# Outputs of the last two layers by groups of tiles inside the pairwise block, attention products in twos, and three first-layer rows per step on ScalarE

### What is the reference?

```python
# third layer; B, S, d = 4, 512, 256; xn = layernorm(x) * gamma + beta
h = xn @ W1.T                                                # 128 features
pair = relu(h[:, :, None, :] - h[:, None, :, :] + b1)        # first layer, S x S pairs
pair = relu(pair @ W2.T + b2)                                # second layer, 64 features
sim = pair @ W3.T + b3                                       # third layer, diagonal set to 0
_, top_idx = top_k(sim, 51)                                  # 51 keys for each query
q, k, v = split(xn @ Wqkv.T + bqkv)                          # 32 heads of 2
ao = softmax(q k / sqrt(2), over the 51 keys) @ v
x = x + (ao @ Wout.T + bout)
# fourth layer
x = x + (layernorm(x) @ (W * scale).T + bias)
```

### What does the change do?

`ON_SCALAR` and `ON_VECTOR` now give ScalarE three of a step's eight first-layer rows in every step (2.75 on average before) and VectorE five (5.25). The products of a tile's 51 keys are kept in pairs of keys (26 x 2, the last a padding key whose score is set to a very low value) where they were in threes (17 x 3). `second_output` and `last_layer` are gone. In their place the pairwise block, after its last step, makes the outputs of tiles 0-3, 4-7, 8-11, 12-14 and 15 as five groups, in PSUM and SBUF that the pair network has left. Residual and biases are added on TensorE by products with the identity and with a row of ones. One bfloat16 identity is no longer made at the start. `spread_out` and `scale_out` do for a group what `finish_statistics` did for all tiles.

```diff
+GROUPS = (range(0, 4), range(4, 8), range(8, 12), range(12, 15), range(15, 16))
...
-    ON_SCALAR = 3 * (((3,), (6, 7)),) + (((3,), (7,)),)
-    ON_VECTOR = 3 * (((0, 1, 2), (4, 5)),) + (((0, 1, 2), (4, 5, 6)),)
+    ON_SCALAR = (((3,), (6, 7)),)
+    ON_VECTOR = (((0, 1, 2), (4, 5)),)
     SEARCH = 3 * ROUNDS
-    THREES = KEEP // 3
-    NEAR = 13
-    WIDE = 3 * HEADS1
+    TWOS = (KEEP + 1) // 2
+    NEAR = 19
+    WIDE = 2 * HEADS1
     (ASKED, WEIGHED, SUMMED, PEAKED, SCORED, TOTALLED, USED, JOINED, INVERTED, MIXED, ATTEND) = (
-        1, 2, 4, 5, 6, 8, 11, 12, 13, 14, 15)
+        1, 3, 5, 6, 7, 9, 12, 13, 14, 15, 16)
...
-        best, at = sb("best", [P, 2, 8]), sb("at", [P, 2, 8 * ROUNDS], U32)
-        got = sb("got", [P, 2, KEEP, 2 * KW])
-        prod = sb("prod", [P, THREES, KW, 3])
-        last = k.blank[:, 0:384].rearrange("p (t e h) -> p t e h", t=THREES - NEAR, e=3)
-        rest, mixed = k.blank[:, 384:384 + HEADS1], k.blank[:, 416:416 + KW]
+        best = k.raw.wqk[:, 0:16].rearrange("p (z n) -> p z n", z=2)
+        at = k.raw.wqk[:, 16:16 + 16 * ROUNDS].bitcast(U32).rearrange("p (z n) -> p z n", z=2)
+        got = sb("got", [P, 2, 2 * TWOS, 2 * KW])
+        prod = sb("prod", [P, TWOS, KW, 2])
+        last = k.blank[:, 0:448].rearrange("p (t e h) -> p t e h", t=TWOS - NEAR, e=2)
+        rest, mixed = k.blank[:, 448:448 + HEADS1], k.raw.w1[:, 0:KW]
...
+        late_flat = unit1[:, :, :, :].rearrange("p r j s -> p (r j s)")
+        ao_t = late_flat[0:KW, 0:1024].rearrange("p (z n) -> p z n", z=2)
+        out_rows = late_flat[:, 1024:3072].rearrange("p (z t d) -> p z t d", z=2, t=TB)
+        out_xt = late_flat[:, 3072:5120].rearrange("p (z c s) -> p z c s", z=2, c=C)
+        result = late_flat[:, 5120:7168].rearrange("p (z t d) -> p z t d", z=2, t=TB)
...
-        def threes(n, lo, t0=0, t1=THREES, wide=HEADS1):
-
-            return got[:, n % 2, 3 * t0:3 * t1, lo:lo + wide].rearrange("p (t e) n -> p t e n", e=3)
+        def twos(n, lo, t0=0, t1=TWOS, wide=HEADS1):
+
+            return got[:, n % 2, 2 * t0:2 * t1, lo:lo + wide].rearrange("p (t e) n -> p t e n", e=2)
...
+            ve.wait_ge(attend, n * ATTEND + ASKED + 1)
+            ve.memset(prod[:, TWOS - 1, 0:HEADS1, 1], GONE).then_inc(attend, 1)
...
+        def score_keys(ve, n):
+            weigh_keys(ve, n)
+            for z in range(2):
+                add_dims(ve, n, z)
+            find_peak(ve, n)
+            take_peak_off(ve, n)
+
+        def mix_keys(ve, n):
+            add_up(ve, n)
+            for d in range(HD1):
+                weigh_values(ve, n, d)
+            weigh_last_values(ve, n)
+            mix_values(ve, n)
+            normalise(ve, n)
...
+        def spread_out(ve, g):
+
+            tiles, w = GROUPS[g], slice(0, len(GROUPS[g]))
+            c = {name: col[:, w] for name, col in late_cols.items()}
+            n = Tally(start=closing_before(g))
+            ve.wait_ge(out_done, g + 1)
+            for i, t in enumerate(tiles):
+                ve.bn_stats(late_stats[:, t, :], held_tile(g, i)).then_inc(closing, n.up())
+            own_stats = late_stats[:, tiles[0]:tiles[-1] + 1, :]
...
-            for n in range(TILES + 3):
...
+            for n in range(TILES):
...
-            ve.wait_ge(attend, TILES * ATTEND)
+            weigh_values(ve, TILES - 3, 1)
+            weigh_last_values(ve, TILES - 3)
+            mix_values(ve, TILES - 3)
+            normalise(ve, TILES - 3)
+            clear_diagonal(ve, TILES - 1)
+            for r in range(ROUNDS):
+                if r:
+                    drop_best(ve, TILES - 1, r - 1)
+                find_best(ve, TILES - 1, r)
+            spread_out(ve, 0)
+            scale_out(ve, 0)
+            score_keys(ve, TILES - 2)
+            spread_out(ve, 1)
+            scale_out(ve, 1)
+            mix_keys(ve, TILES - 2)
+            for g in (2, 3):
+                spread_out(ve, g)
+                scale_out(ve, g)
+            score_keys(ve, TILES - 1)
+            mix_keys(ve, TILES - 1)
+            spread_out(ve, 4)
+            scale_out(ve, 4)
...
+        def keep_ao(act, g):
+            width = len(GROUPS[g]) * P
+            act.wait_ge(ao_turned, g + 1)
+            act.wait_ge(products, 2 * END)
+            if g >= 2:
+                act.wait_ge(out_done, g - 1)
+            act.activation(ao_t[:, g % 2, 0:width], simp[0:KW, 0:width], ACT.Copy).then_inc(ao_kept, 1)
+
+        def close(act, g):
+
+            c = late_cols
+            w = slice(0, len(GROUPS[g]))
+            act.wait_ge(closing, closing_var(g))
+            act.activation(c["std"][:, w], c["var"][:, w], ACT.Sqrt).then_inc(closed, 1)
+            act.wait_ge(closing, closing_before(g + 1))
+            if g >= 2:
+                act.wait_ge(x_turned, pairs_before(g - 1))
+            for i in range(len(GROUPS[g])):
+                act.activation(out_rows[:, g % 2, i, :], held_tile(g, i), ACT.Identity, bias=c["shift"][:, i:i + 1],
+                               scale=c["rstd"][:, i:i + 1]).then_inc(rows_kept, 1)
+            if g >= 2:
+                act.wait_ge(finished, g - 1)
+            for z, pair in enumerate(pairs_in(g)):
+                act.wait_ge(x_turned, pairs_before(g) + z + 1)
+                act.activation(out_xt[:, g % 2, :, 2 * z * P:(2 * z + len(pair)) * P],
+                               simp[:, 0:C * len(pair) * P].rearrange("p (c s) -> p c s", c=C), ACT.Copy).then_inc(x_kept, 1)
+            act.wait_ge(finished, g + 1)
+            if g >= 2:
+                act.wait_ge(stored[g % 2], 16 * (g // 2))
+            for z, pair in enumerate(pairs_in(g)):
+                act.activation(result[:, g % 2, 2 * z:2 * z + len(pair), :].rearrange("p t d -> p (t d)"),
+                               held(g, z, len(pair)), ACT.Copy).then_inc(evicted, 1)
...
-            for n in range(TILES - 2, TILES):
-                weights_of_keys(act, n)
+            keep_ao(act, 0)
+            keep_ao(act, 1)
+            close(act, 0)
+            weights_of_keys(act, TILES - 2)
+            keep_ao(act, 2)
+            close(act, 1)
+            close(act, 2)
+            keep_ao(act, 3)
+            close(act, 3)
+            weights_of_keys(act, TILES - 1)
+            act.activation(late_cols["warm"][:, 0:1], late_cols["var"][:, 0:1], ACT.Sqrt)
+            keep_ao(act, 4)
+            close(act, 4)
...
+        def begin_out(pe, g, turns_of_x):
+            tiles = GROUPS[g]
+            if g >= 2:
+                pe.wait_ge(evicted, pairs_before(g - 1))
+            for z, pair in enumerate(pairs_in(g)):
+                first = tiles[0] + 2 * z
+                region = held(g, z, len(pair)).rearrange("p (t d) -> p t d", d=D)
+                pe.matmul(region, k.ident[:, :], k.x[:, first:first + len(pair), :], start=True, stop=False,
+                          skip_group_check=True)
+                pe.matmul(region, ones_row, wide_row(k.small.bout, len(pair)), start=False, stop=False,
+                          skip_group_check=True)
+            pe.wait_ge(attend, (tiles[-1] + 1) * ATTEND)
+            if g:
+                pe.wait_ge(ao_kept, g)
+            if turns_of_x:
+                pe.wait_ge(x_kept, turns_of_x)
+            for i, t in enumerate(tiles):
+                mm = pe.transpose(simp[0:KW, i * P:(i + 1) * P], k.ao[:, t, :], k.ident[:, :])
+            mm.then_inc(ao_turned, 1)
+            pe.wait_ge(ao_kept, g + 1)
+            for i in range(len(tiles)):
+                mm = pe.matmul(held_tile(g, i), ao_t[:, g % 2, i * P:(i + 1) * P], k.woutt[:, :], start=False, stop=True,
+                               skip_group_check=True)
+            mm.then_inc(out_done, 1)
+
+        def finish_out(pe, g):
+            pe.wait_ge(rows_kept, tiles_before(g + 1))
+            for z, pair in enumerate(pairs_in(g)):
+                if pairs_before(g) + z:
+                    pe.wait_ge(x_kept, pairs_before(g) + z)
+                for c in range(C):
+                    for e, i in enumerate(pair):
+                        at_part = slice((c * len(pair) + e) * P, (c * len(pair) + e + 1) * P)
+                        picked = out_rows[:, g % 2, i, :].rearrange("p (f c) -> p f c", c=C)[:, :, c]
+                        mm = pe.transpose(simp[:, at_part], picked, k.ident[:, :])
+                mm.then_inc(x_turned, 1)
+                pe.matmul(held(g, z, len(pair)).rearrange("p (t d) -> p t d", d=D), ones_row,
+                          wide_row(k.small.bias, len(pair)), start=False, stop=False, skip_group_check=True)
+                pe.wait_ge(x_kept, pairs_before(g) + z + 1)
+                for i in pair:
+                    for c in range(C):
+                        mm = pe.matmul(held_tile(g, i), out_xt[:, g % 2, c, i * P:(i + 1) * P], k.wft[:, c, :],
+                                       start=False, stop=c == C - 1, skip_group_check=True)
+            mm.then_inc(finished, 1)
...
+            pe.wait_ge(hidden, 2 * END)
```

(116 more changed lines are left out.)

72 lines of the change are left out of this document (1 added, 71 removed).

### What did one profiled run look like?

One profiled execution on the slowest core, in us unless ns is written; L12 is line 12 of the kernel. 1 busy time (PEld: TensorE's weight loads), 2 busy tenths in 40 slices (PEclk: granted clock), 3 DMA queues, 4 the chain that ended last, 5 costly groups with the idle time before them and its releaser, 6 DMA issues. The chain is left out here.

```text
span 1901.8 us, 34967 instructions
## 1 busy us (share of the span) xinstructions
PE 1619.4 (85%) x13143; PEld 681.8 (36%) x13143; DVE 1441.7 (76%) x2957; ACT 1226.5 (64%) x1709; POOL 1186.6 (62%) x1103
## 2 busy tenths in 40 slices
PE   6998688888659999999899999999999989995025
PEld 3444545666423332332332332323323323331014
DVE  5655553333379759999898999999998988997556
ACT  3655200233258789898898988988978978884011
POOL 0000067766585577777787777777787777777712
PEclk9999689999879999999999999999999999998557
DMA  7400132999722111111111111111111111111101
GB/s 274 174 1 1 36 103 102 323 335 355 229 85 72 39 51 41 46 47 46 48 45 47 47 45 47 47 48 45 47 45 45 44 50 46 46 47 51 51 13 44
DMA packets 98262, 157.35 MB, mean 83 GB/s; under 512 B 23088, under 2 KB 66224, under 8 KB 98096
## 3 DMA queue, kind: packets, MB, share of 16 engines
q0 software_dynamic: 40448, 95.49, 17.2%
q1 hardware_dynamic: 40240, 42.85, 6.7%
q10 hardware_dynamic: 17408, 16.78, 2.6%
HBM read 109.94 MB, written 45.09 MB: 82 GB/s over the span
## 5 line engine op out<-in xcount | busy, mean ns | idle before, releaser
L1072 POOL DMA_INDIRECT sgot<-kv_rows,sat x816 | 924.3, 1133 | 287.5 <-issue 245.9
L1434 PE MATMUL spre<-sunit,w2t 128*32 128x512 f32 x8192 | 942.2, 597 | 56.1 <-DVE sunit L1184 49.4
L1347 ACT ACTIVATE sunit<-spre,b 128x1024 f32<-128x1024 f32 x512 | 570.9, 1115 | 161.5 <-PE spre L1434 160.9
L1184 DVE TENSOR_SCALAR sunit<-hneg,hplus 128x512 f32<-128x512 f32 x1344 | 571.4, 490 | 17.9 <-PE spre L1434 11.7
L1434 PEld LDWEIGHTS spre<-sunit,w2t 128*32 128x32 f32 x8192 | 290.9, 110 | 659.2 <-issue 510.8
L1341 ACT ACTIVATE sunit<-hneg,hplus 128x512 f32<-128x512 f32 x704 | 482.4, 713 | 0.0
L1444 PE MATMUL ssims<-sunit,bands 128*32 128x512 f32 x2048 | 274.1, 601 | 0.4 <-ACT sunit L1347 0.4
L1219 DVE TENSOR_TENSOR sprod<-sgot,sbeside 128x3264 f32<-128x3264 f32 x16 | 76.2, 4765 | 76.3 <-DMA sgot<-kv_rows,sat 76.0
L1444 PEld LDWEIGHTS ssims<-sunit,bands 128*32 128x32 f32 x2048 | 73.1, 112 | 148.9 <-issue 147.3
L591 POOL MEMSET ebefore<- 128x128 f32 x1 | 0.2, 204 | 193.6 <-POOLq L221 193.6
L792 ACT ACTIVATE epxt<-ebank 128x512 f32<-128x512 f32 x64 | 38.2, 597 | 113.0 <-DVE eyout L770 95.4
(11 more groups left out here) (255 smaller groups left out, 1715.0 us busy)
## 6 DMA issues: line engine op xcount, KB each, us to landing
slot_rows<-blank SPq DMA_DIRECT2D x4, 4096.0 KB, 27.4
ewgu<-gate_up SPq DMA_DIRECT2D x128, 128.0 KB
exin<-slot_rows POOLq DMA_DIRECT2D x64, 256.0 KB, 5.5
slot_out<-eyout ACTq DMA_DIRECT2D x64, 256.0 KB, 4.9
sgot<-kv_rows,sat POOLq DMA_INDIRECT x816
x<-L_attn_x SPq DMA_DIRECT2D x4, 512.0 KB, 5.5
out<-ftmp SPq DMA_DIRECT2D x4, 512.0 KB, 2.9
slot_rows<-erows,slot POOLq DMA_INDIRECT x64, 2.4
```

The costliest lines, as they stand in the source:

```text
L1072: pool.indirect_dma_start(out=got[:, n % 2, key, :], out_offset=None, in_=k.kv_rows[n // TB][:, :], in_offset=bass.IndirectOffsetOnAxis(ap ...
L1184: ve.tensor_scalar(out, a, c, 0.0, ALU.add, ALU.max).then_inc(on_vector, 1)
L1347: act.activation(unit2[:, t % 2, 2 * h:2 * h + 2, :], pre[:, h, :, :], ACT.Relu, bias=b2[:, 0:1]).then_inc(hidden, 1)
L1434: mm = pe.matmul(pre[32 * g:32 * g + 32, h, c % 2, :], k.w2t[:, 32 * (g % 2):32 * (g % 2) + 32], unit1[:, t % R, 2 * c + g // 2, :], start ...
```

### How fast was the old version?

| what | value |
|---|---|
| time, median of 3 runs (lowest, highest) | 1900.23 us (1898.07, 1909.09) |
| the profiled execution's own time, and its span | 1903.57 us, 1901.8 us |
| PE, DVE, ACT, POOL busy over the span | 85%, 76%, 64%, 62% |
| 1100 to 1660 us (560 us): PE, DVE, ACT, POOL busy | 531.5, 522.6, 484.7, 442.4 us |
| 1760 to 1800 us: PE, DVE, ACT, POOL busy | 0.0, 24.3, 1.8, 30.6 us |
| 1870 to 1902 us: PE, DVE, ACT, POOL busy | 21.8, 15.6, 4.5, 6.6 us |

### What was predicted before the run?

GpSimd's gathers were taken to bound the kernel from about 650 to 1816 us. From 1900 us, 7.5 for rows and 47 for the end came off and 6 for late group 3 went on: 1851 us, range 1832 to 1868.

### Faster or slower?

Run time went down by 3.4%.

| | before | after |
|---|---|---|
| median (lowest to highest) | 1903.46 us (1896.87 to 1913.03, 10 runs) | 1838.02 us (1832.10 to 1847.39, 9 runs) |
| profiled execution, own time and span | 1903.57, 1901.8 us | 1843.83, 1842.1 us |
| ratio, 95% interval | | 0.9656 (0.9628 to 0.9684) |

The change makes the kernel 3.4% faster.

The account below looks back on a forecast made before the run.

Parts of the forecast that it names:

- GpSimd sets the pace of the steps: From about 650 to 1816 us GpSimd, not TensorE, bounds the kernel; a tile's 51 gathers take 74 us, all of 16 steps.
- Rows given to ScalarE, 7 to 8 us: Moving 64 of VectorE's first-layer rows to ScalarE shortens GpSimd's gathers, taking 7 to 8 us off.
- Products in twos, counted as nothing: VectorE's products in pairs of keys lie in its slack, except for the last tile, where nothing was counted.
- The end, 61 us down to 14: After the last tile's attention only one tile's output remains: about 14 us instead of 61, so 47 us go.
- Outputs of tiles 12 to 14 (group 3) hold the last tile's scores up by 6 us: VectorE does group 3 before the last tile's scores; at TensorE's lower clock it ends 20 us after the last gather; 6 taken.

### Why was the prediction nearly right, and which step failed?

The forecast was 1851 us, 1832 to 1868; measured were 1838.02 us. The main cause of the gain is the outputs of tiles 0 to 14, which no longer come after everything else: with that part alone the kernel took 0.9799 of the time before, 38 us less, and in its trace the stretch behind the last gather fell from 85.8 to 52.3 us.

- **GpSimd sets the pace of the steps: held.** 51 gathers of 1.15 + 0.30 us fill the time of a tile. With two gathers per tile left out, and VectorE's work the same, a step fell from 4.49 to 4.33 us and the time by about 24 us. That VectorE's own time counts beside it is not ruled out (below).
- **Rows given to ScalarE, 7 to 8 us: held in size.** That part alone measured 7.6 us (ratio 0.9960, 0.9940 to 0.9981). The working was too simple, as it charged first-layer rows with all that the gathers took over 0.94 us: of 154 us in the trace before, about 114 us belong to gathers that ended with such a row. The Trainium skill, SBUF — State Buffer, section Who interferes with whom, says that a `tensor_scalar` in a 2-port mode holds the port pair that VectorE shares with GpSimd; the gathers' mean of 1.15 us in the stretch with such rows, against 0.94 us alone, agrees, though no row names the mode that these ran in.
- **Products in twos, counted as nothing: this step failed.** The prediction laid them into VectorE's slack. Put alone into the kernel before, they took 22 us off (ratio 0.9883, 0.9848 to 0.9917), a third of the whole. That the slack makes them free was assumed and is refuted by this; why they count is shown only in part. An addition or product of VectorE with both inputs in SBUF holds up a gather, and what such gathers took over 0.94 us came to 25, 25 and 18 us in the three traces with products in threes, and to 13 to 22 us in the five with twos: by the means 5 us less. VectorE's own work became 37 us shorter over 16 tiles, and 37 us of reductions over PSUM put into the changed kernel cost 14 to 18 us (about 10 us either way). The products also run faster: 3328 elements in 3.69 us instead of 3264 in 4.70 us. What they write lies 8 bytes apart instead of 12. The Trainium skill, SBUF — State Buffer, section Door 1: The DMA port swizzle, says that SBUF has 16-byte lines and that at least two accesses per line are needed for full rate; 1.11 against 1.44 ns per element agree with that.
- **The end, 61 us down to 14: held.** It became 11.9 us.
- **Outputs of tiles 12 to 14 (group 3) hold the last tile's scores up by 6 us: right in kind, too small.** The last scores began 14.2 us after the last gather instead of 1.7, so 12.5 us later. TensorE's granted clock was 0.50 from 1724 to 1774 us, though it was busy for 45.6 of those 50 us, and VectorE stood 20.9 us before group 3. Another 2.7 us went between the scores and the result, mainly because ScalarE closed group 3 and loaded a table first. With the last scores moved ahead of group 3 the stretch behind the last gather fell by 13.0 us in the trace, but the time was not measurably lower (0.9649 against 0.9656).

By parts, the prediction had 7.5 us for the rows, 41 for the outputs (47 less the 6 of group 3) and 0 for the twos; the runs gave 7.6, 38 and 22. The sum of those is 68 us; the whole change measured 65, where the forecast gain was 48.5. Of these 17 us the forecast time missed only 13, as it started from 1900 us and the kernel before took 1903.

What stays open: how much of the 22 us came through shorter gathers and how much through VectorE's own shorter work. The stretch of the gathers grew by 3.4 us only in the trace with the added reductions, which speaks for the gathers; the 14 to 18 us of its timed runs speak for VectorE's time.

### What carries over to other kernels?

Where GpSimd's gathers are the pace, slack on VectorE is no proof that its operations cost nothing: some of them hold up gathers, and here work put into a wait still cost time. Give such a term a run of its own before it is counted as nothing, and look at where the operands lie as well as at how long an operation lasts. When work is moved under a wait, cost TensorE's share at the clock that it will be granted there, and look at which engine passes that work in order before it reaches the critical operation.

### What did the runs show of the hardware?

An addition or product of VectorE with both inputs in SBUF holds up a gather that starts while it runs, without any first-layer row nearby. The timeline of before, after the last step, shows gathers beside a product that reads PSUM, beside a step of the search for the best keys, and beside two additions within SBUF:

```profile
1752.64 4.45 DVE L1219 TENSOR_TENSOR sprod<-sgot,sbeside 128x3264 f32<-128x3264 f32 x1 [7.55 <-DMA sgot<-kv_rows,sat]
1753.78 0.94 POOL L1072 DMA_INDIRECT sgot<-kv_rows,sat  x1 [0.30 <-issue]
...
1757.04 0.67 DVE L1200 MATCH_REPLACE8 wfraw<-sbest,wfraw 128x512 f32<-128x512 f32 x1
1757.53 0.94 POOL L1072 DMA_INDIRECT sgot<-kv_rows,sat  x1 [0.30 <-issue]
...
1758.78 0.94 POOL L1072 DMA_INDIRECT sgot<-kv_rows,sat  x1 [0.30 <-issue]
1759.15 1.91 DVE L1225 TENSOR_TENSOR sprod<-sprod 128x768 f32<-128x768 f32 x2
1760.03 1.85 POOL L1072 DMA_INDIRECT sgot<-kv_rows,sat  x1 [0.30 <-issue]
```

The gathers that start at 1753.78, 1757.53 and 1758.78 us keep their 0.94 us, the last of them because it started ahead of the additions; the one that starts at 1760.03 us takes 1.85 us. In the changed kernel a gather beside the same kind of addition took 1.61 us. In the eight traces 21 gathers behind the last step start inside such an operation. Twenty are held and end 0.70 to 0.82 us after it; the other started 0.02 us before the operation's end. Of those that start inside a `tensor_tensor` on the products with one input in PSUM (65), a `tensor_reduce` (78) or a `MATCH_REPLACE8` (27), none took longer than 1 us.

Single traces vary. From first to last gather 1182.0 us passed before and 1167.8 us with the outputs alone, over the same rows and products, and the pair network begins between 546.8 and 554.5 us in the eight traces, though little ahead of it was changed: with only the rows turned over to ScalarE it begins at 550.8 us, against 546.8 before. Differences of under some 10 us between two single traces are therefore weak evidence here.
